# The tree stage in two f16 parts per operand, with its logits made two tiles ahead

### Which function is being tuned?

```python
logits = x @ W_in.T + b_in                     # 2048 tokens x (8 trees x 255 nodes)
decisions = (logits > 0)
acts = silu(logits)
current = zeros; dmap = one_hot(current)
for d in range(7):                             # walk down each tree
    moves = decisions at current
    current = (current - (2**d - 1)) * 2 + moves + 2**(d + 1) - 1
    dmap = dmap + one_hot(current)
out = (acts * dmap) @ W_out.T                  # 2048 tokens x 256
return x + out
```

### Which lines change?

Each operand of the tree's products becomes two f16 numbers, a first part and what is left of it, both scaled by a power that is found at run time. A product is then three f16 products (first x first, second x first, first x second) that add up in PSUM.

- The three loads of the tree's weights move from the recurrence's first block to the block that opens linear attention, behind the 11 transfers there.
- In the recurrence's first block VectorE, after its own splits, finds the largest magnitudes of `win`, `wout` and `bin`, has TensorE spread them (one transpose ahead of product 11, one small product ahead of product 13), works out the scales in ten small steps, and makes four second parts of 2048 elements each; ScalarE makes the four first parts after its reads 15 to 18.
- The multiplication of `hist` at the end of the recurrence is gone; the scales take it up.
- GpSimd makes per tile an f16 first part of the states, the copy of x, a whole copy of the states, and their difference in f16.
- TensorE makes the logits of tile n + 2, in f16, between the second and the third group of tile n's output products, and its identity for the residual is one multiplied by the scale.
- A turned group is read twice: ScalarE writes its first part (with scale), then VectorE its second part; only then does the PSUM bank come free and may the group be multiplied. VectorE's order in a tile is: second parts 0 and 1, bias of the next tile, second parts 2 and 3, routing and mask of the next tile. The bias operation also multiplies by a scalar.

```diff
@@ linear_attention, block.sync
                 sp.wait_ge(early.loaded, 96)
-                next_weights.load(sp, io)
+                for weights in next_weights:
+                    weights.load(sp, io)
@@ recurrence, first block
-                @block.sync
-                def _(sp):
-                    next_weights.load(sp, io)
-
@@ TensorE, before product n
+                        if n == 11:
+                            pe.wait_ge(ph.tree_found, 1)
+                            pe.transpose(pst[0:3, 6, 2 * P:3 * P], found[:, :], ident[:, :]).then_inc(ph.tree_turned, 1)
+                        if n == 13:
+                            pe.wait_ge(ph.tree_reduced, 1)
+                            pe.matmul(pst[:, 6, 3 * P:3 * P + 3], ones[0:3, :], spread[:, 1:4], start=True, stop=True
+                                      ).then_inc(ph.tree_spread, 1)
@@ VectorE, after its own splits
+                    dve.wait_ge(tree.loaded, 48)
+                    for k, (raw, _, _, _) in enumerate(layers):
+                        dve.tensor_reduce(found[:, k:k + 1], raw, X_AXIS, ALU.max, apply_absolute_value=True)
+                    dve.tensor_reduce(found[:, 2:3], tree.bin[:, :], X_AXIS, ALU.max, apply_absolute_value=True
+                                      ).then_inc(ph.tree_found, 1)
...
+                    for i, (k, at) in enumerate(HALVES):
+                        raw, first, second, gain_of = layers[k]
+                        dve.wait_ge(ph.tree_first, i + 1)
+                        dve.scalar_tensor_tensor(out=second[:, at], in0=raw[:, at], scalar=gain_of, in1=first[:, at],
+                                                 op0=ALU.mult, op1=ALU.subtract)
@@ ScalarE, after read n
+                        if 15 <= n < 15 + len(HALVES):
+                            k, at = HALVES[n - 15]
...
+                            act.activation(first[:, at], raw[:, at], ACT.Copy, scale=gain_of).then_inc(ph.tree_first, 1)
@@ recurrence, VectorE's end
-                dve.tensor_scalar(hist[:, :, :], hist[:, :, :], 1 / SCALE, None, ALU.mult)
@@ tree_block
+PRODUCTS = ((0, 0), (1, 0), (0, 1))
@@ TensorE
                     for g in range(4):
-                        for c in range(DC):
-                            last = pe.matmul(l_ps[:, g, :], tile[:, par, 0, c, :], win[:, c, g * 512:(g + 1) * 512],
-                                             start=(c == 0), stop=(c == DC - 1))
+                        for i, (px, pw) in enumerate(PRODUCTS):
+                            for c in range(DC):
+                                last = pe.matmul(l_ps[:, g, :], states[:, par, px, c, :], win[:, pw, c, g * 512:(g + 1) * 512],
+                                                 start=(i == 0 and c == 0), stop=(i == 2 and c == DC - 1))
...
+                    def multiply(g):
+                        pe.wait_ge(ph.turn_read, 4 * n + (g + 2))
+                        for j in range(4 * g, 4 * g + 4):
+                            for i, (pm, pw) in enumerate(PRODUCTS):
+                                pe.matmul(y_ps[:, par % 2, 0:D], mT[:, pm, j, :], wout[:, pw, j, :], ...)
+
+                    for g in range(4):
+                        turn(g)
                     pe.wait_ge(ph.out_read, n + 1)
+                    multiply(0)
+                    multiply(1)
+                    if more == 2:
+                        logits_of(n + 2, (par + 2) % TILES_HELD)
+                    multiply(2)
+                    multiply(3)
@@ GpSimd
-                    pool.tensor_copy(tile[:, par, 0, :, :], hist[:, :, at])
-                    pool.tensor_copy(tile[:, par, 1, :, :], x4T[:, :, at]).then_inc(ph.tile_copied, 1)
+                    pool.tensor_copy(states[:, par, 0, :, :], hist[:, :, at]).then_inc(ph.first_copied, 1)
+                    pool.tensor_copy(tile[:, par, :, :], x4T[:, :, at])
+                    pool.tensor_copy(whole[:, par % 2, :, :], hist[:, :, at]).then_inc(ph.first_copied, 1)
+                    pool.wait_ge(ph.first_copied, 2 * n + 2)
+                    pool.tensor_tensor(states[:, par, 1, :, :], whole[:, par % 2, :, :], states[:, par, 0, :, :], ALU.subtract
+                                       ).then_inc(ph.tile_copied, 1)
@@ VectorE
+                def second_parts(n, groups):
+                    for g in groups:
+                        dve.wait_ge(ph.turn_first, 4 * n + (g + 1))
+                        dve.scalar_tensor_tensor(out=mT[:, 1, 4 * g:4 * g + 4, :], in0=t_ps[:, g % 2, :].rearrange(...),
+                                                 scalar=parts.gain_acts, in1=mT[:, 0, 4 * g:4 * g + 4, :], op0=ALU.mult, op1=ALU.subtract
+                                                 ).then_inc(ph.turn_read, 1)
+
+                def work(n, par, more):
+                    if not more:
+                        second_parts(n, range(4))
+                        return
+                    second_parts(n, (0, 1))
+                    add_bias(n + 1)
+                    second_parts(n, (2, 3))
+                    route(n + 1, range(DEPTH))
+                    mask(n + 1)
@@ ScalarE
-                        act.copy(mT[:, 4 * g:4 * g + 4, :], t_ps[:, g % 2, :].rearrange("p (a b) -> p a b", b=P)
-                                 ).then_inc(ph.turn_read, 1)
+                        act.activation(mT[:, 0, 4 * g:4 * g + 4, :], t_ps[:, g % 2, :].rearrange("p (a b) -> p a b", b=P), ACT.Copy,
+                                       scale=parts.gain_acts).then_inc(ph.turn_first, 1)
...
-                    act.copy(res[:, par % 2, :], y_ps[:, par % 2, 0:D]).then_inc(ph.out_read, 1)
+                    act.activation(res[:, par % 2, :], y_ps[:, par % 2, 0:D], ACT.Copy, scale=parts.undo_out).then_inc(ph.out_read, 1)
```

More of the change, by code:

```diff
@@ L2618, in load, with __init__ @@
         sp.dma_start(self.condT[:, :, :], io["condT"]).then_inc(self.loaded, 16)
+class TreeParts:
+    def __init__(self, nc, ctx):
+        sb = lambda name, shape, dt: ctx.enter_context(nc.sbuf_tensor("tree_" + name, shape, dt))
+        self.win = sb("win_parts", [P, 2, DC, WIDTH], F16)
+        self.wout = sb("wout_parts", [P, 2, WC, D], F16)
+        self.scales = sb("scales", [P, 8], F32)
+        self.kept = sb("kept", [P, P], F32)
+        (self.gain_in, self.gain_out, self.undo_in, self.bound, self.gain_acts, self.undo_out, self.spare, self.gain_all) = [
+            self.scales[:, k:k + 1] for k in range(8)]
 class TreeWeights(EarlyWeights):
@@ new lines, in _ @@
+                    step(dve.tensor_scalar(tp.undo_in, top_in, SCALE ** -2, None, ALU.mult))
+                    step(dve.reciprocal(tp.scales[:, 0:2], tree_tops[:, 0:2]))
+                    step(dve.tensor_scalar(tp.scales[:, 0:2], tp.scales[:, 0:2], SCALE, None, ALU.mult))
+                    dve.sem_inc(ph.tree_scaled, 1)
+                    step(dve.scalar_tensor_tensor(out=tp.bound, in0=top_in, scalar=float(D), in1=top_bias, op0=ALU.mult, op1=ALU.add))
+                    step(dve.reciprocal(tp.gain_acts, tp.bound))
@@ L3003, in _, with add_bias, route @@
             def _(dve):
-                def work(n, par, more):
+                def add_bias(n):
                     dve.wait_ge(ph.logits_done, n + 1)
-                    dve.wait_ge(ph.silu_done, n + 1)
-                    dve.tensor_tensor(logits[:, :, :].rearrange("p a b -> p (a b)"),
-                                      l_ps[:, :, :].rearrange("p a b -> p (a b)"), bin_[:, :], ALU.add).then_inc(ph.biased, 1)
+                    dve.scalar_tensor_tensor(out=logits[:, :, :].rearrange("p a b -> p (a b)"),
+                                             in0=l_ps[:, :, :].rearrange("p a b -> p (a b)"), scalar=parts.undo_in, in1=bin_[:, :],
+                                             op0=ALU.mult, op1=ALU.add).then_inc(ph.biased, 1)
                     dve.wait_ge(ph.biased, n + 2)
-                    for d in range(DEPTH):
+                def route(n, depths):
+                    for d in depths:
                         lo, k = 2 ** d - 1, 2 ** d
@@ L3169, in whole_program @@
         tree, gru = TreeWeights(nc, ctx, tree_loaded), GruWeights(nc, ctx, gru_loaded)
-        linear_attention(nc, K, io, linear, gru, first, second)
-        recurrence(nc, K, io, gru, tree, first, states)
-        tree_block(nc, K, tree, first, second, out)
+        linear_attention(nc, K, io, linear, (gru, tree), first, second)
+        tree_parts = TreeParts(nc, ctx)
+        recurrence(nc, K, gru, tree, tree_parts, first, states)
+        tree_block(nc, tree, tree_parts, K[0], first, second, out)
 def kernel(**inputs):
```

68 lines of the change are left out of this document (47 added, 21 removed).

### What did one profiled run look like?

How to read it: one execution, slowest core, us unless ns; L and a number is a source line. 1 busy time by engine, 2 the same in 40 slices (tenths; PEclk the granted TensorE clock), 3 DMA queues, 4 the chain that set the end, 5 groups by cost and what they waited for, 6 DMA issues and landing times. The chain is left out here.

```text
span 3676.7 us, 111532 instructions
## 1 busy us (share of the span) xinstructions
PE 3124.4 (85%) x44266; PEld 2044.4 (56%) x44266; DVE 2214.4 (60%) x9738; ACT 1476.6 (40%) x4167; POOL 643.3 (17%) x361
## 2 busy tenths in 40 slices
PE   7798574798989885679984788899999999999999
PEld 3323342222323222568962334588889889888566
DVE  5412554465555634666648444388888888888554
ACT  3456543255555541477843122233333333332222
POOL 0000000177777770252210000000000000000000
PEclk8769786799999996799987899855555555555999
DMA  1000003000000004311120000100000000000000
GB/s 70 1 1 12 0 1 102 8 7 8 7 7 7 8 2 146 108 66 35 49 94 0 26 0 0 58 5 5 5 5 5 5 5 5 5 5 5 6 9 9
DMA packets 57219, 82.75 MB, mean 23 GB/s; under 512 B 13910, under 2 KB 45356, under 8 KB 55821
## 3 DMA queue, kind: packets, MB, share of 16 engines
q1 hardware_dynamic: 51328, 64.74, 5.5%
q0 software_dynamic: 3408, 9.34, 0.7%
q10 hardware_dynamic: 1988, 1.77, 0.2%
HBM read 54.96 MB, written 16.67 MB: 19 GB/s over the span
## 5 line engine op out<-in xcount | busy, mean ns | idle before, releaser
L1315 DVE TENSOR_REDUCE diff_mx<-diff_m_ps 128x1 f32<-128x512 f32 x512 | 329.8, 686 | 301.5 <-PE diff_m_ps L1168 301.5
L2782 PE MATMUL gru_sums<-gru_keep,gru_u 128*128 128x4 f16 x12288 | 471.3, 166 | 2.3 <-issue 0.3
L2782 PEld LDWEIGHTS gru_sums<-gru_keep,gru_u 128*128 128x128 f16 x12288 | 410.9, 104 | 30.2 <-issue 2.8
L1272 ACT ACTIVATE diff_probs<-diff_s_ps 128x512 f32<-128x512 f32 x512 | 277.9, 595 | 240.3 <-PE diff_s_ps L1162 240.2
L2782 PE MATMUL gru_sums<-gru_hh_parts,gru_u 128*128 128x4 f16 x8192 | 362.3, 166 | 4.5 <-issue 3.7
L1162 PE MATMUL diff_s_ps<-diff_qk 32*128 32x512 f32 x1024 | 289.5, 638 | 64.0 <-DVE diff_mx L1315 56.4
L1168 PE MATMUL diff_m_ps<-diff_qk 32*128 32x512 f32 x1024 | 297.6, 658 | 29.7 <-DMA diff_qk<-diff_qk 21.7
L2782 PEld LDWEIGHTS gru_sums<-gru_hh_parts,gru_u 128*128 128x128 f16 x8192 | 297.6, 104 | 4.8 <-issue 3.7
L1361 POOL TENSOR_TENSOR diff_sums<-diff_sums,diff_probs 128x2048 f32<-128x2048 f32 x64 | 289.3, 4521 | 27.9 <-ACT diff_probs L1272 27.6
L2820 ACT ACTIVATE gru_r_factors<-gru_sums 128x8 f32<-128x8 f32 x512 | 92.2, 180 | 418.7 <-PE gru_sums L2782 418.7
L2782 PE MATMUL gru_sums<-gru_take_rests,gru_u 128*128 128x4 f16 x4096 | 252.8, 166 | 0.0
(11 more groups left out here) (498 smaller groups left out, 6325.7 us busy)
## 6 DMA issues: line engine op xcount, KB each, us to landing
moe_weights<-in_L_ffn_W SPq DMA_DIRECT2D x16, 1024.0 KB, 12.7
expert_slots<-diff_blank SPq DMA_DIRECT2D x1, 5031.0 KB, 22.8
stream_a<-expert_slots SPq DMA_DIRECT2D x39, 129.0 KB, 2.1
diff_qk<-diff_qk SPq DMA_DIRECT2D x128, 32.0 KB, 1.9
moe_weights<-in_L_cond_w_R SPq DMA_DIRECT2D x1, 4096.0 KB, 14.8
moe_both<-expert_pairs SPq DMA_DIRECT2D x4, 1024.0 KB, 9.9
stream_b<-in_x SPq DMA_DIRECT2D x4, 512.0 KB, 7.9
hyp_wf<-in_L_cond_w_f SPq DMA_DIRECT2D x2, 1024.0 KB, 8.6
```

The costliest lines, as they stand in the source:

```text
L1272: act.activation(probs[:, kt, 2 * w + hh, :], s_ps[:, n % 3, :], ACT.Exp, scale=1.0 / math.sqrt(HD)).then_inc(ph.probs_ready, 1)
L1315: dve.tensor_reduce(mx[:, i % 2, kt, at:at + 1], m_ps[:, m % 3, :], X_AXIS, ALU.max).then_inc(ph.maxes_ready, 1)
L2782: last = pe.matmul(sums[:, par, g, m * B:(m + 1) * B], part[:, g, c, m * P:(m + 1) * P], state[:, c * B:(c + 1) * B], start=False, stop=(l ...
```

### What were the times without the change?

| | us |
|---|---|
| median of 3 runs | 3687.96 |
| the runs | 3687.96, 3689.42, 3660.94 |
| the profiled execution | 3678.53 |
| its span, first to last instruction | 3676.7 |
| mean granted TensorE clock | 0.777 |

### What was expected?

TensorE was taken to bound the last stage, with a 16.48 us tile period. Last stage -31.9 and earlier stages +1.9 gave -30.0 us: 3648.5 from the profiled run, 3658 from the median; named 3655 us, range 3625 to 3673.

### What happened to the run time?

Run time went down by 0.75%.

The median went from 3682.4 us (3655.62 to 3691.85, 20 runs) to 3651.62 us (3633.06 to 3670.31, 20 runs). The ratio is 0.9925, 95% interval 0.9906 to 0.9943: 27.6 us of 3682.4, with 21 to 35 inside the interval; the two medians alone lie 30.8 us apart. The forecast's sum was 30.0 us of 3678.53, a ratio of 0.9918; the time that it named was 3655 us, in a range from 3625 to 3673. The profiled execution took 3641.66 us, its span 3639.8.

The account below looks back on a forecast made before the run.

Parts of the forecast that it names:

- The loop: Last stage's tile loop: TensorE's period falls from 16.48 to 14.20 us, -28.3 us from first to last transposes.
- Rival A: Tile loop: VectorE sets the period, or GpSimd delays its second parts; gain only 15 to 23 us, 3665 to 3673; chance 0.17.
- Rival B: Tile loop: TensorE needs 0.54 us less per tile, VectorE's 13.66 bounds; 7.6 us more gain, 3647 us; chance 0.17.
- Rival C: Tile loop: TensorE's granted clock falls to 1.2 GHz as it idles more; low throughout, near 3840 us; chance 0.04.
- The start: Last stage's start: rescaling gone, GpSimd operations added, f16 logits shorter; first transposes 3.0 us sooner.
- The end: After the last transposes: residual done by 9.2 us with its drain, ScalarE's last copy 0.08 dearer; -0.6 us.
- The earlier stages: Before the last stage: three transfers ahead of linear attention +1.4 us, two small TensorE operations in input projections +0.5; sum +1.9.

Follow-up runs that it names:

- experiment 2: order_last: the changed kernel with the logits of tile n + 2 made after tile n's residual instead of between its output products; 3663.97 us, period 14.52.
- experiment 5: The changed kernel with logits after the residual, and GpSimd also waiting for the current tile's first transposes; 3650.36 us, period 14.21.
- experiment 6: The changed kernel with the residual moved between the second and third group of transposes; 3646.98 us, period 13.82.
- experiment 10: best: the changed kernel with residual between transposes behind a zeros product, idle products at tile 0 and last mask, tree loads moved back; median 3629.91 us, ratio 0.9902.
- experiment 7: The changed kernel with 18 idle f16 products on TensorE before the last tile's mask; 3654.87 us.
- experiment 4: The changed kernel with one more, unread VectorE addition of 1024 elements per tile between routing and mask; 3667.64 us.
- before_held: The kernel before the change with 33312 bytes of SBUF per partition held, unused, through the recurrence; 3654.3 us.
- b_again: The first experiment: the kernel before the change, run and traced again with nothing edited; 3685.54 us.

### Why the forecast came out

**The loop: right, and by its own working.** Each f16 step as priced: 0.216 for 512 columns, 0.109 for 256. Second part 0.76 in the chain and 0.74 in the sum; the third group of transposes 2.18 us after the first (3486.32 - 3484.14) where 2.15 stood; period 14.19 for 14.20; VectorE's slack 0.54 for 0.55. The last period, which VectorE was to set at 13.66, is 3625.64 - 3612.02 = 13.62. First to last transposes 212.78 for 212.5. Prices by operation form, taken from another stage and scaled by size, held to 0.02 us.

**Rival A** fell in the changed kernel: no second part is longer beside GpSimd. Its mechanism is real and sits 5 us further on in the same tile (experiments 2 and 5); what protects the changed kernel is that GpSimd is released by a result that comes when VectorE has only work on PSUM. **Rival B** asked for less time on TensorE; the steps allow none. The 131 ns for 512 columns that the Trainium skill gives (TensorE: Matmul & The Clock Gate, "Back-to-back issue gap") have no row here: the trace has 0.216 at full clock. But most of the 0.54 us that the rival counted are real: another edit had 0.37 of them (experiments 6 and 10). **Rival C**, the clock, did not touch the changed kernel's loop in its profiled execution and did touch its end; with the same loop it touched tile 0 in experiment 7, and with 0.56 us of idling at the mask it comes into the later tiles (experiment 4).

**The start: right in this pair, and partly by luck.** Timeline of the changed kernel, against the earlier trace rows:
```profile
3395.58 0.67 POOL L3067 TENSOR_TENSOR tree_states<-tree_whole,tree_states 128x256 f16<-128x256 f32 x1
...
3396.30 6.81 PE L3018 MATMUL tree_l_ps<-tree_win_parts,tree_states 128*128 128x512 f16 x24 [6.90 <-POOL tree_states L3067]
```
The subtraction 0.67 for 0.65, TensorE's start 6.59 us after GpSimd's last copy instead of 7.56 (1.0 sooner, 1.3 forecast), first logits 6.81 for 7.1; the first transposes 2.9 sooner for 3.0. In the four other traces with the f32 tree the same stretch took 28.5 to 28.7 us three times and 26.1 once; in the other traces with the f16 tree 23.2 to 24.7, and where it was over 24 tile 0 then lost up to 2.5 more (experiment 7). The logits before the first transposes carry the difference (8.81 to 10.04 us for the same first 16 instructions in f32): the moment at which the clock returns moves, and a single pair can't price this to better than 2.5.

**The end: the term that was mis-sized.** "-0.6" was worked from the transposes at full clock; it measured +1.1. The step that failed is the one that took over the earlier trace rows's pattern although the same text had TensorE without logits before the last mask. Before, the last transposes took 1.09 and 1.14, at full clock; after, TensorE had idled 4.45 us and they took 1.97 twice. The chance that the clock falls was weighed for the loop only; experiment 7, which keeps TensorE at work there, gets 1.7 us back and lands on the working's 9.2.

**The earlier stages: right.** The barrier, with the three loads issued ahead of it:
```profile
2013.33 0.43 SPq L2643 DMA_DIRECT2D tree_win<-in_L_ffn_W_in_T  x1
...
2014.32 0.45 SPq L2645 DMA_DIRECT2D tree_wout<-in_L_ffn_W_out_T  x1
2015.93 0.69 DVE L2411 COPY lin_xb<-stream_b 128x1024 f32 x1 [8.88 <-PEq L126]
```
8.16 us for 6.67: +1.5 where +1.4 stood, and experiment 10 has it back. In the input projections
```profile
2321.37 2.28 DVE L2784 TENSOR_REDUCE tree_found<-tree_bin 128x1 f32<-128x2048 f32 x1
...
2327.69 0.27 PE L2729 MATMUL gru_mix<-ident,tree_found 128*3 128x128 f32 x1
...
2350.83 0.78 ACT L2816 ACTIVATE gru_gx<-gru_mix,gru_vb,gru_gain 128x512 f32<-128x512 f32 x1 [0.72 <-PE gru_mix L2737]
```
the search ends at 2323.65 and is asked for at 2327.69, 4.0 us later, as forecast; the stage grew by 0.65 where +0.5 stood.

**What was left out.** The recurrence was taken as unchanged, for its instructions are; it costs some 5 us. Put in with the end's 1.7, the working gives -30.0 + 5 + 1.7 = -23 us, a ratio of 0.994, just inside the measured interval (0.9906 to 0.9943), where the 30.0 of the forecast lies too. So the mechanism held, and that the total came out this near is in part luck: two terms of 6.7 us together were missing, and the interval is 14 us wide.

**The stretch ahead of the change.** 590.9 or 606.4 us to the differential stage's start, 2007.77 or 2023.18 to linear attention: no instruction there differs, and all of the 15.4 us is there by the differential stage. Over this study the start of linear attention's block lies at 1992.1 to 2026.4, for kernels of either kind (before_held 1994.2, best 1992.1; b_again 2026.4, order_last 2022.3). One view tells them apart, the busy time of 200 to 500 us (columns as in the earlier trace rows); first the changed kernel, then the first experiment:
```profile
200.00:500.00 300.00, 232.19 (x1285) 103.20 (x1278) 115.20 (x378) 182.78 (x314) 0.00 (x0) 0.87 0.01 4
```
```profile
200.00:500.00 300.00, 239.50 (x1275) 101.38 (x1268) 102.33 (x319) 174.65 (x286) 0.00 (x0) 0.83 0.01 4
```
The late ones (from 2011.6 on) have 0.83 to 0.84 there, the early ones (up to 2007.8) 0.87 to 0.89. So most of the 30 us by which runs of one kernel differ goes with TensorE's clock in the first stages; what makes that clock differ from run to run no run shows. A gain of 30 us is read from the stage that it belongs to, or from many runs.

### What carries over to other kernels?

Price a loop by operation form and size from rows of any stage, add both engines' sums up, and name the smaller slack: here two sums 0.54 us apart also bounded what the next edit could be worth, and it got 0.37. Before the engine that is the bound is given less to do, look where it will now idle, at the ends of the loop too, and ask what its clock does there; a few products that nothing reads before a known wait are cheap cover. And when an engine that is far from the bound is released earlier, look what then runs beside it: a wait that seems useless can be worth 0.3 us per tile.

### What did the runs show that was not expected?

- GpSimd and VectorE lengthen each other where VectorE has both inputs in SBUF: mask 2.29 to 2.64, GpSimd's subtraction 0.67 to 0.99; with one input in PSUM, nothing (1.41 for two, with and without).
- TensorE's clock fell from 2.4 to 1.2 GHz after 4.45 us without work (0.50 in the stretch after it), in four tiles after 0.56 and 1.13 us of idling (others with the same kept it), and in the first tile of four kernels after 1.86 and 1.21; it did not in the first 15 tiles of the changed kernel, where 1.14 and 0.24 us are idle.
- With two accumulations started on the two halves of one bank's columns, part of the output lost its residual (experiment 6); with a product with zeros over the whole, 0.27 us, and no start after it, nothing was lost (experiment 10). That the second start undoes the first is inferred from these two.
- 448 steps of a recurrence whose instructions are the same ran longer in every kernel with the f16 tree, by 4.4 us on average. The bytes of SBUF held through it and six semaphores more did not bring it about. Not tried: the place of its code in the program, and the other transfers' queues.
